# Window mixing on a cyclically shifted image: 64 whole windows with masked weights in place of 81 padded ones

## The edit

The image is held cyclically shifted by 4 rows: the rows are loaded from DRAM at a shifted row (a wrap splits a transfer in two), and stored back in the same way; the columns are shifted when the normalized pixels are written to `xn`. The shifted image is 8x8 whole windows, 64 for 81. A window on the right or lower edge now holds two (in the corner four) border windows of the padded image, which must not mix: for these TensorE uses copies of the weights in which the products of one part with the other are zero (`wT` gets 4 variants, made once with two masks). An image takes 2 steps of 16 pairs of windows (16 steps for 24). PSUM is one tensor of 8 banks whose parts are used in turn; the turned tiles are evacuated 1024 columns at a time, and the result is added in pieces of 1024 and 768 columns and two edges. Of the eight bias parts of a step VectorE takes 2 and ScalarE 6 (before, 4 and 4). GpSimd takes over part of the normalization of channels 128 to 255. The first two images that the second stage reads are in the shifted order, so their normalization there is done in two instructions instead of one.

```diff
 WS, SHIFT, MIX_HEADS = 8, 4, 16
 MIX_CH = C // MIX_HEADS
-WIN_ROWS = (H + WS) // WS
-PAIRS = (W + WS + 15) // 16
-PAD_W = PAIRS * 16
-WR = 3
-GROUPS = WIN_ROWS // WR
-GP = WR * PAIRS
-FILLS = (GP + 1) // 2
+WINS = W // WS
+GROUPS = 2
+WR = WINS // GROUPS
+GR = WR * WS
+GP = WR * WINS // 2
+FILLS, QUADS, BACKS = 4, MIX_HEADS // 4, 4
+PIECES = (1, 2)
...
-        at_least(dve, sem["scaled"], b)
+        if normal_done is None:
+            at_least(dve, sem["scaled"], b)
+        else:
+            normal_done()
...
         x = K["images"] + [sb("image2", [P, CT, H * W])]
-
-        xpad = sb("xpad", [P, CT, WIN_ROWS, 2 * PAIRS, WS * WS])
+        xn = sb("xnorm", [P, CT, WINS, H, WS])
         xT = sb("xT", [P, GP, C])
         yT = sb("yT", [P, GP, C])
         w_in = sb("w_in", [WS * WS, MIX_HEADS + 1, WS * WS])
-        wT = sb("wT", [P, MIX_HEADS, WS * WS])
+        wT = sb("wT", [P, 4, MIX_HEADS, WS * WS])
+        left = sb("left", [P, 2])
+        upper = sb("upper", [P, 2])
...
-        t_ps = psum("t_ps", [P, 2, 512])
-        m_ps = psum("m_ps", [P, 2, 2, 512])
-        k_ps = psum("k_ps", [P, 2, 512])
-        stat_ps = m_ps[:, 1, 0, 480:484]
+        ps = psum("mix_ps", [P, 8, 512])
+        stat_ps = ps[:, 0, 0:4]
...
-        LOAD_ROWS = ((0, 16), (16, 40), (40, 64))
-        STORE_ROWS = ((0, 20), (20, 44), (44, 64))
         x_loaded = [[sem(f"x_loaded{i}_{g}") for g in range(GROUPS)] for i in range(2)]
+        x_first = [sem(f"x_first{i}") for i in range(4)]
...
+        N_T, N_M, N_K = FILLS, QUADS, BACKS
         STEPS = [(b, g) for b in range(B) for g in range(GROUPS)]
+        BY_DVE = ((0, 0), (1, 0))
+        BY_ACT = [(k, half) for k in range(QUADS) for half in range(2) if (k, half) not in BY_DVE]
+
+        def dram_rows(r0, r1):
+
+            cut = H - SHIFT
+            return [(y + SHIFT if y < cut else y - cut, y, n) for y, n in
+                    ((r0, min(r1, cut) - r0), (max(r0, cut), r1 - max(r0, cut))) if n > 0]
 
         def rows_of(b, ct):
             return x[b % 3][:, ct, :].rearrange("p (h w) -> p h w", w=W)
 
+        def loads_before(b):
+
+            return b // 2 if b % 2 == 0 else b // 2 + 1
+
+        def pair(f):
+
+            return 2 * ((f + 1) % 2)
+
+        def chain_at(b, g):
+
+            return b + 1 if g == 0 and b + 1 < B else B if b == B - 1 and g == GROUPS - 1 else None
...
+            def load(b, r0, r1, loaded):
+                for y, at, n in dram_rows(r0, r1):
+                    sp.dma_start(x[b % 3][:, :, W * at:W * (at + n)],
+                                 x_in[b, :, :, :].rearrange("(t p) h w -> p t (h w)", p=P)[:, :, W * y:W * (y + n)])\
+                        .then_inc(loaded, 16)
+
+            for k in range(4):
+                load(0, 16 * k, 16 * k + 16, x_first[k])
             for g in range(GROUPS):
+                load(1, GR * g, GR * g + GR, x_loaded[1][g])
...
+                sp.wait_ge(k_taken, N_K * (GROUPS * b + g + 1))
+                for y, at, n in dram_rows(GR * g, GR * g + GR):
+                    sp.dma_start(x1_dram[b, :, W * y:W * (y + n)].rearrange("(t p) n -> p t n", p=P),
+                                 x[b % 3][:, :, W * at:W * (at + n)]).then_inc(x_stored[b % 2][g], 16)
                 if b < B - 2:
+                    sp.wait_ge(x_stored[b % 2][g], 16 * PIECES[g] * (b // 2 + 1))
                 if b + 3 < B:
+                    load(b + 3, GR * g, GR * g + GR, x_loaded[(b + 3) % 2][g])
+
+
+
+        def part(op, b, g, ct, what, w):
+
+            src, sc, nb = rows_of(b, ct)[:, GR * g:GR * g + GR, :], T["sc"][:, ct:ct + 1], T["nb"][:, ct:ct + 1]
+            dst = xn[:, ct, :, GR * g:GR * g + GR, :]
+            if what == "inner":
+                src = src[:, :, SHIFT:W - SHIFT].rearrange("p r (s c) -> p s r c", c=WS)
+                dst = dst[:, 0:WINS - 1, :, :]
+                if ct == 1:
+                    src, dst = src[:, :, WS * w:WS * w + WS, :], dst[:, :, WS * (w ^ 1):WS * (w ^ 1) + WS, :]
+            else:
+                c0, y0 = (0, W - SHIFT) if what == "right" else (SHIFT, 0)
+                src, dst = src[:, :, y0:y0 + SHIFT], dst[:, WINS - 1, :, c0:c0 + SHIFT]
+                if ct == 1:
+                    src = src.rearrange("p (t v r) c -> p t v r c", v=2, r=WS)[:, :, w, :, :]
+                    dst = dst.rearrange("p (t v r) c -> p t v r c", v=2, r=WS)[:, :, 1 - w, :, :]
+            return op(dst, src, sc, nb)
+
+        EDGES = [(0, "right", 0), (0, "left", 0)] + [(1, side, v) for side in ("right", "left") for v in range(2)]
+
+        def rows_by_act(b, g):
+            return WR if (b, g) == (0, 0) else 2 if g == 0 else 1
+
+        def act_parts(b, g):
+            return [(0, "inner", 0)] + [(1, "inner", w) for w in range(rows_by_act(b, g))]
+
+        def pool_parts(b, g):
+            return [(1, "inner", w) for w in range(rows_by_act(b, g), WR)] + EDGES
...
+            def normal(dst, src, sc, nb):
+                return pool.tensor_scalar(dst, src, sc, nb, ALU.mult, ALU.add)
+
+            def normal_slots(b, g):
 
                 pool.wait_ge(ns["scale"], b + 1)
+                at_least(pool, t_full, N_T * (GROUPS * (b - 1) + g + 1))
+                for ct, what, w in pool_parts(b, g):
+                    last = part(normal, b, g, ct, what, w)
                 last.then_inc(edge_ready, 1)
...
             for n, (b, g) in enumerate(STEPS[GROUPS:]):
+                normal_slots(b, g)
                 if n + 1 < QT:
                     lay_out(n + 1)
-                normal_edges(b, g)
 
...
+            def normal(dst, src, sc, nb):
+                return act.activation(dst, src, ACT.Identity, bias=nb, scale=sc)
+
+            def normal_slots(b, g):
 
                 act.wait_ge(ns["scale"], b + 1)
+                at_least(act, t_full, N_T * (GROUPS * (b - 1) + g + 1))
+                for ct, what, w in act_parts(b, g):
+                    last = part(normal, b, g, ct, what, w)
+                last.then_inc(xn_ready, 1)
+
+            def fill(s, f):
                 if f == 0:
+                    at_least(act, m_full, N_M * s)
+                act.wait_ge(t_full, N_T * s + f + 1)
+                act.activation(xT[:, 4 * f:4 * f + 4, :].rearrange("p a c -> p (a c)"),
+                               ps[:, pair(f):pair(f) + 2, :].rearrange("p a n -> p (a n)"), ACT.Copy).then_inc(t_taken, 1)
+
+            def add_bias(s, k, half):
+
+                act.wait_ge(m_full, N_M * s + k + 1)
                 for j in range(2):
+                    h = MIX_HEADS // 2 * half + 2 * k + j
                     last = act.activation(yT[:, :, MIX_CH * h:MIX_CH * h + MIX_CH],
+                                          ps[:, 2 * k + half, j * GP * MIX_CH:(j + 1) * GP * MIX_CH]
                                           .rearrange("p (a c) -> p a c", c=MIX_CH),
                                           ACT.Identity, bias=bias[:, h:h + 1])
                 last.then_inc(m_taken_act, 1)
...
+                at_least(act, k_full, N_K * s)
+                for k, half in BY_ACT:
+                    add_bias(s, k, half)
+                image = chain_at(b, g)
+                if s + 1 < len(STEPS):
+                    for f in range(FILLS):
+                        fill(s + 1, f)
+                        if f == 1 and image is not None and image < B:
+                            norm_std(act, image, T, ns)
+                if s + 2 < len(STEPS):
+                    normal_slots(*STEPS[s + 2])
...
+            def turn(s, f):
+
+                b, g = STEPS[s]
                 if f == 0:
+                    pe.wait_ge(xn_ready, s + 1)
+                    pe.wait_ge(edge_ready, s + 1)
+                if f < 2 and s > 0:
+                    k = 1 - f
+                    pe.wait_ge(m_taken, len(BY_DVE) * (s - 1) + k + 1)
+                    pe.wait_ge(m_taken_act, len(BY_ACT) * (s - 1) + k + 1)
+                if f >= 2:
+                    pe.wait_ge(t_taken, N_T * s + f - 1)
+                for a in range(4):
+                    column, row = 2 * f + a // 2, GR * g + 2 * WS * (a % 2)
                     for ct in range(CT):
+                        o = (a % 2) * C + ct * P
+                        last = pe.transpose(ps[:, pair(f) + a // 2, o:o + P],
+                                            xn[:, ct, column, row:row + 2 * WS, :].rearrange("p r c -> p (r c)"),
+                                            K["ident"][:, :])
                 last.then_inc(t_full, 1)
 
+            def mix(s):
+
+                b, g = STEPS[s]
+                pe.wait_ge(t_taken, N_T * (s + 1))
                 for k in range(QUADS):
+                    if k == 2:
+                        at_least(pe, k_taken, N_K * s)
                     for j in range(2):
                         for half in range(2):
                             h = MIX_HEADS // 2 * half + 2 * k + j
                             for row in range(2):
```

(179 more changed lines are left out.)

175 lines of the change are left out of this document (26 added, 149 removed).

## What the kernel has to compute

```python
WS, SHIFT, HEADS = 8, 4, 16                     # x: (8, 256, 64, 64)
x = jnp.transpose(x, (0, 2, 3, 1))
x = jnp.pad(x, ((0, 0), (4, 4), (4, 4), (0, 0)))          # 72 x 72
xw = x.reshape(B, 9, 8, 9, 8, C)
xw = jnp.transpose(xw, (0, 1, 3, 2, 4, 5)).reshape(-1, 64, 16, 16)
xw = jnp.transpose(xw, (0, 2, 1, 3))                      # window, head, pixel, channel
y = jnp.einsum('nhjd,hij->nhid', xw, w) + b[None, :, :, None]
...                                                       # back to (B, 72, 72, C)
y = y[:, 4:68, 4:68, :]
...
x = x + _L0_conv_ref(_gn(x), ...)      # _gn: 32 groups of 8 channels
x = x + _L1_conv_ref(_gn(x), ...)      # projections, 5x5 and 1x1 convolutions, linear attention
```

## Baseline

| | value |
|---|---|
| time, median of 3 | 2619.73 us |
| span of the profiled execution | 2613.5 us |
| TensorE busy over the span | 2464.0 us (94%) |
| VectorE busy | 2045.9 us (78%) |
| ScalarE busy | 1577.8 us (60%) |
| GpSimd busy | 1133.2 us (43%) |
| first multiplication of the mixing starts | 36.7 us |
| last store of the mixing issued | 359.28 us |

### One profiled run, no edit

How to read it: one execution, slowest core, us unless ns; L and a number is a source line. 1 busy time by engine, 2 the same in 40 slices (tenths; PEclk the granted TensorE clock), 3 DMA queues, 4 the chain that set the end, 5 groups by cost and what they waited for, 6 DMA issues and landing times. The chain is left out here.

```text
span 2613.5 us, 62159 instructions
## 1 busy us (share of the span) xinstructions
PE 2464.0 (94%) x22829; PEld 1891.7 (72%) x22829; DVE 2045.9 (78%) x2869; ACT 1577.8 (60%) x2144; POOL 1133.2 (43%) x1631
## 2 busy tenths in 40 slices
PE   5888889999999999979999999999999979999998
PEld 4666667777778778767777777777777746666665
DVE  7777668778877877788888888888888767887885
ACT  5888855666556666666666666666666534334343
POOL 7732327878768777800000000000000048888887
PEclk9999999999999999989999999999999989999999
DMA  7655238888888898998888888888888777777774
GB/s 264 254 199 209 110 113 306 324 321 290 314 311 292 294 334 301 302 243 205 200 199 204 199 199 204 200 199 205 199 198 204 207 241 280 281 277 272 262 270 129
DMA packets 300327, 628.28 MB, mean 240 GB/s; under 512 B 50656, under 2 KB 248032, under 8 KB 294752
## 3 DMA queue, kind: packets, MB, share of 16 engines
q1 hardware_dynamic: 295072, 590.90, 73.5%
q10 hardware_dynamic: 4048, 31.11, 3.3%
q0 software_dynamic: 1008, 3.67, 0.4%
HBM read 327.81 MB, written 300.94 MB: 241 GB/s over the span
## 5 line engine op out<-in xcount | busy, mean ns | idle before, releaser
L1834 POOL TENSOR_TENSOR ql<-image,qh 128x1024 fp32r<-128x1024 f32 x128 | 306.1, 2423 | 999.0 <-ACT qh L1862 999.0
L1490 PE MATMUL c_ps<-dh,wh 128*128 128x512 f32 x1152 | 474.1, 412 | 14.5 <-DVE wl L1640 13.2
L1402 ACT ACTIVATE dh<-image 128x1632 fp32r<-128x1632 f32 x192 | 301.3, 1569 | 277.8 <-PE c_ps L1490 261.2
L1490 PE MATMUL c_ps<-dh,wl 128*128 128x512 f32 x1152 | 454.1, 394 | 0.0
L1490 PE MATMUL c_ps<-dl,wh 128*128 128x512 f32 x1152 | 452.5, 393 | 0.0
L1598 DVE TENSOR_TENSOR dl<-image,dh 128x1632 fp32r<-128x1632 f32 x192 | 355.9, 1854 | 59.8 <-ACT dh L1402 59.8
L1056 PE MATMUL o_ps<-xh,wqh 128*128 128x512 f32 x768 | 320.3, 417 | 11.1 <-issue 7.9
L1056 PE MATMUL o_ps<-xl,wqh 128*128 128x512 f32 x768 | 304.4, 396 | 0.0
L1056 PE MATMUL o_ps<-xh,wql 128*128 128x512 f32 x768 | 303.1, 395 | 0.0
L1490 PEld LDWEIGHTS c_ps<-dh,wh 128*128 128x128 f32 x1152 | 217.0, 188 | 70.5 <-DVE wl L1640 13.3
L1490 PEld LDWEIGHTS c_ps<-dl,wh 128*128 128x128 f32 x1152 | 216.5, 188 | 51.8
(11 more groups left out here) (209 smaller groups left out, 5387.5 us busy)
## 6 DMA issues: line engine op xcount, KB each, us to landing
qkv_scratch<-stage SPq DMA_DIRECT2D x384, 408.0 KB, 4.1
image<-qkv_scratch SPq DMA_DIRECT2D x189, 816.0 KB, 6.3
qr_scratch<-qs SPq DMA_DIRECT2D x128, 256.0 KB, 3.2
yq_scratch<-qy SPq DMA_DIRECT2D x64, 512.0 KB, 6.8
image<-qr_scratch SPq DMA_DIRECT2D x128, 256.0 KB, 6.3
image<-yq_scratch SPq DMA_DIRECT2D x128, 256.0 KB, 5.7
ox<-x_scratch SPq DMA_DIRECT2D x8, 4096.0 KB, 15.1
out<-ox SPq DMA_DIRECT2D x7, 4096.0 KB, 12.7
```

The costliest lines, as they stand in the source:

```text
L1402: act.activation(dh[kind][:, :], raw[kind], ACT.Copy).then_inc(hi_ready, 1)
L1490: last = pe.matmul(c_ps[:, bank(hp, j, kind, m), :], w[hp][:, kind, part, o:o + P], cells[:, :, HALF * dy:HALF * dy + HALF * NB], start=(k ...
L1834: pool.tensor_tensor(two_of(ql, n, tp), two(n, tp), two_of(qh, n, tp).bitcast(F32), ALU.subtract)\
```

## Expected

The prediction took TensorE and ScalarE to bind the mixing together: sixteen steps of 229 us for 322 us gain 93 us, less 7 us of GpSimd stalls and some 3 us for masks, leaving 83 us: 2537 us, range 2512 to 2568.

## On the chip

New time over old: 0.9603, so faster.

The changed kernel takes 2517.99 us (median of 4, 2514.64 to 2519.52) where the kernel before took 2621.55 us in the same series: ratio 0.9603, 95% interval 0.959 to 0.9615, 103.6 us less.

The account below looks back on a forecast made before the run.

Parts of the forecast that it names:

- The terms that were to be given back: In the mixing: 7 us of stalls by GpSimd and some 3 us for masked weight copies and split instructions.
- the length of a step: In the mixing: 13.7 us a step, about 14.3 us in a mean step, so 229 us for sixteen where 322 were.
- TensorE's part: Per mixing step: 6.8 us of transposes, 3.9 us of multiplications and 1.3 to 2.6 us of short ones, together 12.7 us.
- The price of the short multiplications: In the mixing: 64 to 128 short matmuls a step with 64-row weights, 20 ns each, 1.3 to 2.6 us.
- The way in which the change would have lost: In the mixing: short multiplications at 0.107 us each, mean step 22.7 us, about 2671 us in all; chance of slower 0.03.
- The binding engines: In the mixing before: TensorE and ScalarE bind together, busy 77.14 and 76.62 us of 90 us.
- The prediction's sum for the chain: In a mixing step: multiply, last bias, four evacuations and turning back through fewer buffers, 13.7 us.
- The stalls by GpSimd: In the mixing: GpSimd's share 7 to 8 us a step, nearly 20 us in the first five; 7 us of stalls.
- The masks and the split instructions: In the mixing: masked copies of the weights and split instructions cost some 3 us.

## Afterwards

### Why the prediction was right, and which of its terms were off

The prediction said 2537 us, range 2512 to 2568, 83 us less than before. Measured were 2517.99 us, 103.6 us less than the kernel before in the same series. The direction, the range and the length of a step held. The terms that were to be given back did not appear, and the reason for the length of a step was only half seen: that its sum came out is in part luck.

**The main cause.** The mixing became 97.8 us shorter (322.6 to 224.8 us) by two things of about the same size. Fewer windows: with only the ninth and tenth column of windows taken out of the old kernel, the whole got 46.9 us shorter, with TensorE busy 48.5 us less and its waits hardly changed in the sum. Larger hand-overs (in a hand-over TensorE fills a tile in PSUM and another engine empties it before TensorE may write there again): with these made small again in the new kernel (4 transposes and 512 columns for 8 and 1024, one by one in turn), the whole got 38.9 us longer and the stage 40.0 us, 24.3 us as waits of TensorE and 15.8 us as busy time, mostly the ends of runs left alone at a wait. Small hand-overs also meant half the columns waiting in PSUM and more moments between VectorE's additions, and these three were not taken apart. The new division of the bias (8.3 us in the trace when undone) and the move of normalization to GpSimd (5.7 us when undone) are small; 4.2 and 1.6 us of these are TensorE's busy time at a lower granted clock (0.98 and 0.99 for 1.00). The four numbers add up to 99.8 us in the starts of the projections where 99.3 us were to be explained, but that should not be pressed: the first was measured in the old kernel, with 288 pairs of windows and not 256 and with no masks, taking windows out removed some hand-overs as well, and whether the four are independent wasn't tried.

**The length of a step: right as a number.** The prediction had 14.3 us for a mean step, 229 us for sixteen. Measured: multiplications of every second step start 28.5, 29.1 and 28.4 us apart, 14.3 us a step, and 224.8 us for the stage, 14.05 us a step. TensorE's part was 12.7 us by the prediction and 12.9 us in the trace (206.2 us over 16); ScalarE's 12 us, and 10.9 us in the trace (174.6 us over 16).

```profile
91.30 2.24 PE L559 MATMUL mix_ps<-xT,wT 64*64 64x224 f32 x64
...
119.83 2.24 PE L559 MATMUL mix_ps<-xT,wT 64*64 64x224 f32 x64
...
148.93 2.24 PE L559 MATMUL mix_ps<-xT,wT 64*64 64x224 f32 x64
...
177.31 2.24 PE L559 MATMUL mix_ps<-xT,wT 64*64 64x224 f32 x64
```

**The price of the short multiplications: right.** The prediction took 20 ns for each short multiplication that the masks add. Against a kernel with one multiplication in place of the two to four, 64 more per step cost 20 ns each and 128 more 24 ns each by the weight loads, and 16 ns each by TensorE's busy time. The way in which the change would have lost, 0.107 us for each, did not occur. Taking them all out gave back 10 us of the stage and not their 24 us of TensorE time.

**The binding engines: half right.** The prediction named TensorE and ScalarE. TensorE does bind (92% busy), but the second is VectorE. Of TensorE's 18.6 us of waits in the stage 14.4 us end with VectorE (4.9 and 0.8 us before turning back, 3.8 and 2.8 us before turning, 2.1 us before multiplying) and 1.7 us with ScalarE. Adding 22 us of work to ScalarE lengthened the waits by 3.7 us; moving 21 us of work from ScalarE to VectorE lengthened them by 4.3 us although ScalarE was relieved by as much; and when 24 us of TensorE's work were taken out, its idle time rose by 15.1 us, most of it waits for VectorE. The prediction's sum for the chain (multiply, last bias, four evacuations, turning back) left out VectorE's adding, which the trace of before showed as TensorE's largest wait: 26.5 us of the 51 us before turning, multiplying and turning back. That this wait would shrink to 5.7 us with fewer, larger additions was not in the argument. The sum came out since it was reckoned without that wait, and this was luck: nothing in it would have been different for the new kernel with small hand-overs, whose stage took 264.8 us, 16.6 us a step and not 14.3.

**The stalls by GpSimd: mis-sized.** The prediction took 7 to 8 us of normalization per step from a tensor_scalar of 512 columns that took 2.04 us elsewhere in the kernel, and set 7 us of stalls in all against it. The instructions of the new kernel took 0.71 us for 448 columns, 65.5 us in all and so 4.1 us a step; that is less than GpSimd's normalization before (98.9 us), and no wait of TensorE in the stage ended with GpSimd. No time given back shows.

```profile
L418 POOL TENSOR_SCALAR xnorm<-image,m_sc,m_nb 128x448 f32<-128x448 f32 x25 | 17.6, 713 | 77.0 <-DVE m_nb L148 76.9
```

The Trainium skill (GPSIMD Engine Reference, section 3.1) gives 769 ns for 512 elements in a tight loop. By that, 448 columns would be about 0.67 us, an estimate; the measured 0.71 us is near it, and the row of 2.04 us that the prediction used is not. That row is a maximum with zero in the next stage, and the 0.71 us are a multiplication with an addition. Why the other instruction is slower wasn't tried.

**The masks and the split instructions: mis-sized.** The prediction gave 3 us. The first multiplication started at 35.1 us and not at 36.7. VectorE had made the masked copies by 27.3 us, while ScalarE and GpSimd normalized, so they cost nothing. The 1.6 us come from the first step's turning: it starts 0.2 us earlier, and 32 transposes, without a wait in between, take 7.9 us to the first multiplication where 30 with waits for ScalarE's evacuations took 9.2 us. The way from the last store to the projections took 7.4 us for 7.3. So this term was a gain of about 1.5 us. With 5 us more in the steps, 7 us of stalls that did not come and these 4.5 us, the 83 us become the 99.3 us that the start of the projections shows; 1.3 us more fell in the later stages, and the last 3 us of the 103.6 are between the two profiled executions and the medians.

### What to carry to other kernels

When two engines hand tiles to each other through a few banks, try a tile of twice the size as well as less work: half as many hand-overs of twice the size were here worth nearly as much (39 us) as leaving out a fifth of the windows (47 us). Whether it is the number of hand-overs or the larger buffer that pays wasn't separated. Widening ScalarE's evacuation alone, from two instructions of 512 columns to one of 1024 with as many hand-overs, was worth nothing that the times show (0.9 us in the medians). Look, for the engine that seems to bind, at which engine releases it: the one to relieve first is the one named there (VectorE), not the one whose busy share stood next to TensorE's before the change (ScalarE).

The Trainium skill (Perfetto Trace Analysis, Optimizing Scalar/DVE Operations) says that where ScalarE and VectorE aren't saturated but cause bubbles on other engines, breaking up instructions may allow work to be completed sooner. Here it was not completed sooner: VectorE was busy 82% of the stage, TensorE waited for it, and with VectorE's additions, ScalarE's evacuations and TensorE's runs broken in two the stage got 40 us longer.

### What the runs showed of the hardware

- In the mixing of the new kernel, cutting multiplications of 256 columns into 224 and 32 (64 more in a step) added 20 ns for each additional weight load of 64x64; cutting them into pieces of 224, 112, 32 and 16 (128 more in a step) added 24 ns each. By TensorE's busy time it was 16 ns each. 64 loads took 2.13 us and 192 took 6.12 us, 33 and 32 ns each in the mean; 32 loads with 256 columns behind each took 1.50 us, 47 ns each.
- A run of transposes is charged its end once: 0.60 us for four, 1.04 us for eight. The same 992 transposes of the stage were 127.9 us of busy time in runs of eight (61.9 and 66.0) and 155.7 us in runs of four (72.6 and 83.1).
- One ScalarE instruction over two banks of PSUM took 1.03 us for 1024 columns, two of 512 together 1.08 us: the width as such saves 0.05 us.
- On GpSimd a tensor_scalar that multiplies and adds cost 1.6 ns per column in the mixing (448 columns in 0.71 us), and one that takes the maximum with zero 4 ns in the next stage (512 in 2.04 us, the mean of the first six).
